# Blank pages written between the second phase's last loads, and a reordered opening, in an attention and mixture-of-experts block

## The edit

1. SyncE's 16 `fill`s move from a block in front of page 33's load to groups of 3, 3, 3, 3, 2 and 2 in front of the loads of pages 27 to 32. The wait for all fills stays in front of page 33's load.
2. TensorE projects k of the second unit after the eighth value product instead of after the sixth.
3. ScalarE copies out its value products 4 and 6 before it takes q and k of the second unit.
4. VectorE copies out its values 5 and 7 without the second unit's sines between them. Those sines, and the third unit's, are done after the first unit's maxima: one after each of tiles 0, 1 and 2, and the fourth after the second unit's first maximum.
5. In the first unit, ScalarE does the exponentials of a tile before its projection job and its copies, in all four tiles.

```diff
--- before.py
+++ after.py
@@ -83,6 +83,7 @@
 SENDS_LATER = [2, 8, 10, 12, 16]
 GIVEN_FIRST = 6
 FIRST_SUM = 73
+FILLS_AT = {27: (0, 3), 28: (3, 6), 29: (6, 9), 30: (9, 12), 31: (12, 14), 32: (14, 16)}
 SUMS = [[(0, 4), (4, 8)], [(0, 2), (2, 4), (4, 8)]]
 
 
@@ -438,9 +439,9 @@
                 sp.dma_start(xg[ds(row, 128), :], blank).then_inc(filled, 16)
 
             for J in range(BLOCKS):
-                if J == FROM[2]:
+                if J in FILLS_AT:
                     sp.wait_ge(fill_ready, 1)
-                    for e in range(NX):
+                    for e in range(*FILLS_AT[J]):
                         fill(e)
                 load_tile(J)
             sp.wait_ge(mid_free, JOB_DONE[("wo", B - 1, 1)])
@@ -525,7 +526,7 @@
             project(0, 1)
             for k in range(8):
                 first_values(k)
-                if k in (2, 5):
+                if k in (2, 7):
                     project(1, k // 4)
 
             def job_on_pe(job):
@@ -770,10 +771,10 @@
             A(shift_b[:, :, :], bank[4][:, :].rearrange("p (b e) -> p b e", b=B), ACT.Copy).then_inc(wide_ev, 1)
             first_values(0)
             first_values(2)
+            first_values(4)
+            first_values(6)
             unscale(1, 0)
-            first_values(4)
             unscale(1, 1)
-            first_values(6)
 
             def exps(u, i):
                 n = (i + 1) * 128
@@ -859,14 +860,16 @@
                 u, i = divmod(g, QT)
                 b, hp = divmod(u, HP)
                 job = slot_a(u, i) if u < UNITS else ("n", UNITS - 2) if i == 1 else None
+                if u == 0:
+                    exps(u, i)
                 if job:
                     job_on_act(job)
-                first = i % 2 == 1 and u < UNITS - 1
+                first = i % 2 == 1 and 0 < u < UNITS - 1
                 if first:
                     exps(u, i)
                 if 0 <= g - LAG < STEPS:
                     evacuate(g - LAG)
-                if not first and u < UNITS:
+                if not first and 0 < u < UNITS:
                     exps(u, i)
                 if g == STEPS + 2:
                     take_turned(0)
@@ -995,9 +998,7 @@
             first_values(1)
             sine(0, 1)
             first_values(3)
-            sine(1, 0)
             first_values(5)
-            sine(1, 1)
             first_values(7)
             v.memset(minus[:, :], -1.0).then_inc(consts, 1)
             v.memset(ones_h[:, :], 1.0).then_inc(consts, 1)
@@ -1326,7 +1327,12 @@
                     follow(b - 1, hp, i)
                 if b == B - 1 and (hp, i) == (1, 0):
                     take_table(0)
-                if i % 2 == 1 and u + 2 < UNITS:
+                if u == 0:
+                    if i < 3:
+                        sine((1, 1, 2)[i], i % 2)
+                elif u == 1 and i == 0:
+                    sine(2, 1)
+                if u and i % 2 == 1 and u + 2 < UNITS:
                     sine(u + 2, i // 2)
             def add_up(half, n, end_n):
```

## The computation

```python
def attention(x):                         # per batch
    q, k, v = (x @ w.T + b for w, b in ((wq, bq), (wk, bk), (wv, bv)))   # 16 heads x 64
    q, k = rope(q, k)                     # q * cos + rotate(q) * sin
    scores = where(causal, -inf, q @ k.T)
    return softmax(scores / 8) @ v @ wo.T + bo

def experts(x):
    logits = -sum((x - keys) ** 2) + x @ rw.T + rb
    topv, topi = top_k(logits, 4)
    out = gelu(x @ w1[e].T + b1[e]) @ w2[e].T + b2[e]      # for the chosen experts
    return sum(softmax(topv) * out)

h = layernorm(x) * (1 + ca) + sa;  x = x + ga * attention(h)
h = layernorm(x) * (1 + cb) + sb;  x = x + gb * experts(h)
```

## The kernel as it stood

| | |
|---|---|
| time, median of 3 runs | 661.0 us (660.79 to 662.81) |
| profiled execution, its own time | 667.35 us, span 665.5 us |
| TensorE (PE) busy | 591.0 us, 89% |
| VectorE (DVE) busy | 455.9 us, 69% |
| ScalarE (ACT) busy | 409.9 us, 62% |
| GpSimd (POOL) busy | 388.1 us, 58% |
| PE busy and granted clock, 20 to 30 us | 4.29 of 10 us, 0.89 |
| 30 to 40 us | 7.80 of 10 us, 0.77 |
| 40 to 50 us | 9.46 of 10 us, 0.66 |
| 50 to 60 us | 10.00 of 10 us, 1.00 |
| 532 to 538 us | 6.00 of 6 us, 1.00 |
| 538 to 544 us | 1.46 of 6 us, 0.93 |
| 544 to 550 us | 6.00 of 6 us, 0.78 |
| 550 to 600 us | 50.00 of 50 us, 1.00 |

### Profiler output for the unedited kernel

The page is one execution under the profiler, slowest core; times in us unless marked ns, Lnnn a source line. Parts: engine busy times, 40 slices in busy tenths (PEclk is TensorE's granted clock), DMA queues, the critical chain, the costliest instruction groups (busy, mean ns, idle before and its releaser), DMA issues. The chain is left out here.

```text
span 665.5 us, 15458 instructions
## 1 busy us (share of the span) xinstructions
PE 591.0 (89%) x4980; PEld 398.9 (60%) x4980; DVE 455.9 (69%) x1059; ACT 409.9 (62%) x1236; POOL 388.1 (58%) x404
## 2 busy tenths in 40 slices
PE   5689999999999999989989988998897979999970
PEld 4245456556456546546555645646786869999860
DVE  5477777686857986866787675786767646655754
ACT  3365775675764775765467566465565647777750
POOL 0746444656843467965467798524656777755550
PEclk9879999999999999998999989899999989999995
DMA  7113122322311221121121222121003434322424
GB/s 248 65 64 125 64 94 84 107 94 79 111 67 44 77 84 64 64 90 56 61 79 64 91 79 73 64 76 50 26 22 110 130 108 118 103 77 74 165 69 158
DMA packets 41682, 57.82 MB, mean 87 GB/s; under 512 B 8323, under 2 KB 23955, under 8 KB 41347
## 3 DMA queue, kind: packets, MB, share of 16 engines
q1 hardware_dynamic: 35138, 45.23, 21.1%
q0 software_dynamic: 5600, 10.43, 4.4%
q10 hardware_dynamic: 864, 1.18, 0.5%
HBM read 28.56 MB, written 16.56 MB: 68 GB/s over the span
## 5 line engine op out<-in xcount | busy, mean ns | idle before, releaser
L785 ACT ACTIVATE p_sb<-pair,row_max 128x128 f32<-128x128 f32 (+3 forms) x256 | 132.7, 527 | 50.5 <-DVE row_max L1008 50.2
L1008 DVE TENSOR_REDUCE row_max<-pair 128x2 f32<-128x256 f32 (+3 forms) x128 | 104.8, 820 | 47.5 <-PE pair L617 46.7
L1415 POOL TENSOR_TENSOR qk<-raw,rot_s 128x512 f32<-128x512 f32 x64 | 82.7, 1292 | 88.0 <-PE pair L617 69.1
L1410 POOL TENSOR_TENSOR raw<-raw,rope 128x512 f32<-128x512 f32 x64 | 85.8, 1341 | 61.8 <-DMA rot_s<-raw 61.3
L614 PE MATMUL pair<-qk 64*128 64x384 f32 (+3 forms) x512 | 107.9, 499 | 6.5 <-DVE vo L991 5.0
L1472 POOL DMA_INDIRECT yk<-vo,row_of x79 | 83.3, 1055 | 42.3 <-issue 17.8
L629 PE MATMUL turned<-ident,p_sb 128*128 128x128 f32 x640 | 97.0, 283 | 9.6 <-ACT pt_all L794 4.9
L629 PEld LDWEIGHTS turned<-ident,p_sb 128*128 128x128 f32 x640 | 72.8, 143 | 33.3 <-ACT p_sb L785 14.4
L836 ACT ACTIVATE qk<-pair,raw 128x128 f32<-128x128 f32 x212 | 60.6, 369 | 33.4 <-PE pair L469 31.0
L645 PE MATMUL bank<-pt_all,vo 128*64 128x256 f32 (+3 forms) x512 | 76.7, 442 | 3.6 <-issue 3.6
L745 ACT ACTIVATE raw<-bank,bqk 128x512 f32<-128x512 f32 x64 | 44.1, 689 | 50.6 <-PE bank L469 47.1
(11 more groups left out here) (234 smaller groups left out, 1192.6 us busy)
## 6 DMA issues: line engine op xcount, KB each, us to landing
rot_s<-raw SPq DMA_DIRECT2D x128, 128.0 KB, 2.0
vo<-xg SPq DMA_DIRECT2D x79, 80.0 KB, 1.9
fw<-in_w SPq DMA_DIRECT2D x16, 258.0 KB, 2.9
stage<-in_w SPq DMA_DIRECT2D x16, 256.0 KB, 2.6
xg<-in_dummies SPq DMA_DIRECT2D x7, 480.0 KB, 4.5
ot<-yk SPq DMA_DIRECT2D x8, 256.0 KB, 4.5
xg<-in_blank SPq DMA_DIRECT2D x16, 80.0 KB
yk<-vo,row_of POOLq DMA_INDIRECT x79, 2.4
```

The costliest lines, as they stand in the source:

```text
L785: A(p_sb[i][a][:, 0:n], pair[i % 2][:, a, 0:n], ACT.Exp, bias=row_max[u % 2][:, k:k + 1], scale=-1.0, accum_out=row_sum[u % 2][:, k:k + 1] ...
L1008: v.tensor_reduce(row_max[u % 2][:, 2 * i:2 * i + 2], pair[i % 2][:, :, 0:(i + 1) * 128], axis=AX.X, op=ALU.min).then_inc(maxed, 1)
L1410: g.tensor_tensor(raw[m][:, :], raw[m][:, :], rope[:, 0, :], ALU.mult).then_inc(cos_done, 1)
L1415: g.tensor_tensor(qk[:, u % 2, m, :], raw[m][:, :], rot_s[m][:, :], ALU.add).then_inc(rot_sum, 1)
```

## Measured

The edit saved 0.62% of the run time.

The kernel takes 658.5 us (median of 20 runs) beside 662.6 us for the kernel before in the same series: a ratio of 0.9938, 95% interval 0.9916 to 0.9961. That is 4.1 us less, with an interval of 2.6 to 5.6 us. Executions of one kernel lie far apart here (657.6 to 666.8 us for the kernel before), so the two profiled executions differ by more than the medians: spans of 665.5 and 657.6 us.

The account below looks back on a forecast made before the run. The prediction took TensorE to bound the kernel, with the change acting where it stands idle: 4 us at the opening plus 1.5 us at the blank pages, 5.5 us off 661.0, giving 655.5 us, range 652.5 to 659.0.

Parts of the forecast that it names:

- First step: Opening: with the second unit's sines moved behind VectorE's value copies, the first scores start near 25.5 us, 5 us earlier.
- A step that the forecast took for granted: Opening: after first scores 5 us earlier, some is given back, and the second unit's scores come about 4 us earlier.
- Second step: Opening: about 4 us at the second unit's scores carries to the end, as TensorE is nearly always busy from 50 us.
- two places where time is given back: Opening: ScalarE waits near 30 us for GpSimd before the third unit's q; a sine delays the fourth maximum near 33.5 us.
- Third step: Blank pages: spreading fills removes no issue from SyncE's queue, makes pages 30 to 32 late, and gains 1.5 us.
- the last fill's landing: Blank pages: one stall becomes several short ones and only this landing is hidden, 1.2 us gained.
- a higher clock: Blank pages: perhaps another half us from a clock that stays above the 0.78 after the long stall.
- The way to a slower kernel: Second and third units' rotation becomes the limit, split stalls hold the clock low over pages 30 to 36: 664 us; slower 0.05.

## Afterwards

### Why the prediction was right, and where two of its terms were too large

**The outcome.** The forecast was 655.5 us from 661.0, faster, by 4 us at the opening and 1.5 us at the blank pages. Measured were 658.5 us from 662.6: 4.1 us (2.6 to 5.6), ratio 0.9938 (0.9916 to 0.9961). The 3.0 us between forecast and measured time are 1.4 us of gain that did not come and 1.6 us of starting point (the measured time lies near the upper end of the range, 659.0), as the median of three runs of the kernel before was 661.0 us and that of 20 was 662.6. The main cause is the opening: with it alone the kernel measured 0.9961 (0.9935 to 0.9988), with the spread blank pages alone 0.9992 (0.9960 to 1.0023).

**First step, right: the first scores waited for a value copy.** Before, TensorE was idle for 4.98 us until VectorE's last value copy, which stood behind sines that waited for swapped rows (timeline of VectorE in the kernel before):

```profile
26.13 0.69 DVE L982 TENSOR_TENSOR rot_s<-rot_s,rope 128x512 f32<-128x512 f32 x1 [3.84 <-DMA rot_s<-raw]
26.74 0.68 DVE L991 TENSOR_SCALAR vo<-pair 128x512 f32<-128x512 f32 x1
28.69 1.13 DVE L982 TENSOR_TENSOR rot_s<-rot_s,rope 128x512 f32<-128x512 f32 x1 [1.27 <-DMA rot_s<-raw]
```

The forecast was 5 us earlier; the scores came 5.25 us earlier, measured from the second projection in both traces (14.00 to 8.75 us).

**A step that the forecast took for granted: that the rest follows.** The wait is the first of three links, and the change takes out all three. With VectorE's copies moved ahead and nothing else, the first scores came 4.0 us earlier, but TensorE then waited 3.79 us at the third tile, as the first maximum still stood behind a sine; the second unit's scores were 1.2 us earlier and the kernel measured 1.0010 (0.9983 to 1.0038). With the whole new opening but ScalarE's order, TensorE waited there 3.64 us for exponentials behind a projection job that waited for GpSimd; the second unit's scores were 2.4 us earlier and the kernel measured 1.0002 (0.9980 to 1.0023). With ScalarE's order alone the first wait stayed at 4.98 us: 1.0016 (0.9991 to 1.0042). So the traces show the links, each by the wait that is left when it is left out. Among these kernels only those with all three have an interval below 1.

**Second step, too large: 4 us carried to the end.** In time the opening alone gave 2.6 us (0.8 to 4.3), and in the traces with equal clock its lead was 2.2 us at the third unit, 2.8 at the fifth and 2.5 at the thirteenth. The second unit's scores seem to be 4.9 to 6.0 us earlier there (22.82 us after the second projection with the old opening, 17.94 and 16.79 with the new), but a part of this is the clock. With the old opening TensorE was busy for 6.1 us at the lower level of its clock (0.50) ahead of these scores, with the new one for 3.4 us in one trace and not at all in the other, where it came behind them. At half speed that is at most 3.1, 1.7 and 0 us lost, so by estimate the lead was 3 to 3.5 us, where the forecast said 4. Of that about one more is given back before the third unit: TensorE stood idle between the second and the third unit's first scores for 2.24 us with the old opening and for 3.17 (whole change) and 3.47 us (opening alone) with the new. The forecast named two places where time is given back, and both are in the trace of the kernel after: ScalarE waits 2.58 us for GpSimd ahead of the third unit's q, and a sine holds the fourth maximum (VectorE and ScalarE):

```profile
28.78 0.69 ACT L746 ACTIVATE raw<-bank,bqk 128x512 f32<-128x512 f32 x1 [2.58 <-POOL qk L1421]
...
32.06 0.69 DVE L985 TENSOR_TENSOR rot_s<-rot_s,rope 128x512 f32<-128x512 f32 x1 [1.49 <-DMA rot_s<-raw]
32.67 1.22 DVE L1009 TENSOR_REDUCE row_max<-pair 128x2 f32<-128x1024 f32 x1
```

It did not see the third, the next batch's normalisation, which the sooner maxima now drive into GpSimd's sums (timeline of VectorE and GpSimd in the kernel after):

```profile
33.61 1.26 POOL L1416 TENSOR_TENSOR raw<-raw,rope 128x512 f32<-128x512 f32 x1
33.80 3.84 DVE L950 TENSOR_SCALAR tmp<-x_tok,mv,rstd 128x128 f32<-128x128 f32 x4
35.00 1.33 POOL L1421 TENSOR_TENSOR qk<-raw,rot_s 128x512 f32<-128x512 f32 x1
36.30 1.26 POOL L1416 TENSOR_TENSOR raw<-raw,rope 128x512 f32<-128x512 f32 x1
```

The same four instructions with the old opening, first in the trace of the kernel before, then in that with the blank pages spread, where GpSimd stood idle for 0.88 us beside them:

```profile
39.08 2.42 DVE L947 TENSOR_SCALAR tmp<-x_tok,mv,rstd 128x128 f32<-128x128 f32 x4
...
38.77 1.10 DVE L948 TENSOR_SCALAR tmp<-x_tok,mv,rstd 128x128 f32<-128x128 f32 x4
...
39.82 2.39 POOL L1411 TENSOR_TENSOR raw<-raw,rope 128x512 f32<-128x512 f32 x1 [0.88 <-DMA rot_s<-raw]
```

They take 1.10 us beside an idle GpSimd, 2.42 us where its work covers a part of theirs, and 3.84 us where it covers all of it, and TensorE's transposes of their result wait 0.92 us for them in the kernel after, where they did not wait for VectorE with the old opening. When the fourth maximum was put ahead of its sine in the new opening, TensorE's wait ahead of this one was 0.88 us, as against 2.02 in the kernel after, this one 1.95 us as against 0.92, and the third unit's scores started within 0.13 us of where they did; the ratio was that of the new opening alone (0.9964, 0.9935 to 0.9994). So this is where an earlier maximum is given back. The Trainium skill, in "SBUF — State Buffer", section "Who interferes with whom", says that VectorE and GpSimd share one pair of SBUF ports, that tensor_scalar is among the operations that can take it, and that whoever comes second is blocked until the first instruction ends. The traces agree in both directions: VectorE's 1.10 us grew to 3.84 beside three instructions of GpSimd that kept their 1.26 to 1.33 us, and the multiplication of GpSimd at 39.82 us, which takes 1.26 us at 33.61 us in the rows before, took 2.39, with VectorE's copy `fw<-bv_col` (39.79 us) and a sine (40.40 us) running beside it.

**Third step, right in its mechanism, too large in its size: 1.5 us at the blank pages.** That SyncE's queue is full, and that spreading the fills over it only moves the lateness from page 33 to pages 31 and 32, came out as said: one wait of 4.54 us became waits of 1.64 and 2.42 us. The forecast counted 1.2 us for the last fill's landing, now hidden, and perhaps half a microsecond for a higher clock, 1.5 us in its sum. The traces show about 0.6 us: from the turning of page 28 to that of page 37 the mean was 23.99 us in two traces with spread pages and 24.61 us in six with a block. Two things in the kernel after stand against the rest. Page 32's load, issued at 530.00 us right behind two fills, landed after 3.15 us, where these loads take 1.9 in the median. And the clock fell no less (windows of the kernel after; the last three columns are the granted clock, the DMA share and GB/s):

```profile
528.00:538.00 10.00, 7.00 (x56) 6.11 (x57) 2.86 (x8) 3.57 (x12) 7.56 (x9) 0.83 0.36 110
538.00:544.00 6.00, 6.00 (x71) 5.46 (x70) 3.62 (x13) 4.42 (x16) 4.53 (x5) 1.00 0.41 115
```

Over the pages behind the waits, page 33 took 538.80 - 536.36 = 2.44 us and page 32 took 536.36 - 533.20 = 3.16 us, where the pitch at full clock is 2.03 us: 1.5 us lost to the clock, as against 1.4 us before (546.90 - 543.45 = 3.45 us for page 33). The time itself could not resolve this term: with the blank pages spread and nothing else the kernel measured 0.9992 (0.9960 to 1.0023), which leaves room for 0, 0.6 and 1.5 us.

**The way to a slower kernel** that the forecast named, the second unit's rotation turning into the limit, did not come about: that unit's scores waited 0.22 us for GpSimd's sum.

**What stays open.** How much each link is worth, and the blank pages, is not settled by these times, as the clock differs from one kernel's runs to the next's. A straight line through times and mean granted clocks, one slope for the kernel before and the four kernels that ran beside it, gives at equal clock 2.0 us less for the new opening alone, 1.3 less for it without ScalarE's order, 0.4 less for VectorE's copies alone and 1.3 less for the spread blank pages alone, each with about 1.0 us either way. So ScalarE's order, by the ratios the whole of the opening's gain, may be a small part of it, and the blank pages may be worth more than their traces show. Whether a change in the order makes the clock fall more or less often was not tested. And the two parts alone add up to 0.9953, the whole measured 0.9938; the intervals cover the difference.

### What to carry to other kernels

An idle time with one releaser in the profile is often the first link of several: before pricing it, follow what the freed engine needs next (here copies, then a maximum, then exponentials), and count the gain where the path becomes dense again, here 5.2 us at the first scores and 2.2 to 2.8 us from two units later on. Spreading transfers over a queue that issues without a pause removes nothing from the queue; it pays only as far as something else waited for their landing. Where executions lie 1% apart, compare traces by the starts of the same instruction, counted from one that the change can't touch, and only traces whose granted clock on the way is the same: here 0.96 beside 0.91 would have made 3.1 us of a lead of 2.2.

### What the runs showed of the hardware

- Four fp32 tensor_scalar instructions of 128x128 took 1.10 us with GpSimd idle for most of the time and 3.84 us beside three of its tensor_tensor instructions, and one of GpSimd's grew from 1.26 to 2.39 us beside a copy and a tensor_tensor of VectorE.
- TensorE's granted clock fell to its lower level for some microseconds after the sparse opening in all eight traces, but not equally: with the same opening, 40 to 50 us went at 0.66 in one execution and at 1.00 in another, and the two stood 1.5 to 2.1 us apart from there on.
- A blank page on SyncE's queue, with its row number read from memory, cost 1.3 us of issue (16 in 20.47 us), and a page load 1.2 us. With 16 fills and 16 loads in a row the issue is the limit: the DMA engines were busy for 0.39 and 0.40 of the time meanwhile. The Trainium skill, in "DMA: Bandwidth & Descriptors", section "Issuing engines are not separate DMA queues", calls the time to initiate a DMA usually small relative to the DMA; here it is two thirds of the 1.9 us that a load takes to land. That page adds that issuing from several engines saves only this time; no run here shows it.
